# Edge pass of a graph attention layer: three buffers of sums, weights read from the gathered rows, four heads scaled on ScalarE

## What was changed

The buffers of sums go from two to three, and with them the distance between `prep` and `add` on VectorE; the one-hot buffers go from four to six. ScalarE scales four heads instead of three, so VectorE scales four instead of five, and VectorE reads the weights from the 65th columns of the gathered rows in SBUF. The transposed weights then have one reader, and their two PSUM banks give way to one place in a bank that is shared with the transposed scores, with one more wait before it is written.

```diff
--- before.py
+++ after.py
@@ -618,8 +618,9 @@
 GI = (4,) + (8,) * 26 + (4, 4)
 GS = tuple(sum(GI[:j]) for j in range(len(GI) + 1))
 RING = 40
-OR = 4
-HA = 3
+OR = 6
+AB = 3
+HA = 4
 
 
 def phase_gat(nc, K, tab0, oht, pend, pqd, acc):
@@ -669,11 +670,10 @@
         fx = p.sb("fx", [1, H0])
         neg = p.sb("neg", [1, H0])
         ohf = p.sb("ohf", [1, 2, P])
-        psA = [p.ps(f"psA{u}", [P, 2, D]) for u in range(2)]
+        psA = [p.ps(f"psA{u}", [P, 2, D]) for u in range(AB)]
         psD = p.ps("psD", [P, D])
         psM = p.ps("psM", [P, D])
-        psP = [p.ps(f"psP{u}", [P, D]) for u in range(2)]
-        psZ = psM[:, 0:P]
+        psZ = psP = psM[:, 0:P]
         psI = psM[:, P:P + 2]
         psC = psM[:, P + 8:3 * P + 10]
         psF = psD[:, 3 * P + 8:3 * P + 8 + H0]
@@ -780,7 +780,8 @@
             def turn_weights(g):
                 n = H0 * tiles(g)
                 t.wait_ge(pe, g + 1)
-                tens.transpose(psP[g % 2][:, 0:n], pT[0:n, :], K.ident[0:n, 0:n]).then_inc(pt, 1)
+                wait(t, pc, g)
+                tens.transpose(psP[:, 0:n], pT[0:n, :], K.ident[0:n, 0:n]).then_inc(pt, 1)
                 if g:
                     t.wait_ge(fxd, g)
                     t.wait_ge(ohd, g)
@@ -790,10 +791,10 @@
                     tens.matmul(psF, ohf[:, g % 2, :], neg[:], start=False, stop=True).then_inc(ft, 1)
 
             def item(n):
-                u, r = n % 2, n * SUP % RING
+                u, r = n % AB, n * SUP % RING
                 t.wait_ge(ready, n + 1)
                 t.wait_ge(scaled, n + 1)
-                wait(t, added, n - 1)
+                wait(t, added, n - AB + 1)
                 for f in range(2):
                     for h in range(SUP):
                         ins = tens.matmul(psA[u][:, f, 0:HW], oh[:, n % OR, h, :], G[:, r + h, f * HW:(f + 1) * HW],
@@ -843,7 +844,7 @@
                 c.wait_ge(pt, g + 1)
                 for r, o, k in runs(g):
                     ins = sc.activation(G[:, r:r + k, 0:H0 * HC].rearrange("p t (h c) -> p t h c", c=HC)[:, :, :, HD],
-                                        psP[g % 2][:, 0:n].rearrange("p (h t) -> p t h", h=H0)[:, o:o + k, :], ACT.Copy)
+                                        psP[:, 0:n].rearrange("p (h t) -> p t h", h=H0)[:, o:o + k, :], ACT.Copy)
                 ins.then_inc(pc, 1)
 
             def scale(n):
@@ -942,14 +943,12 @@
                                  K.rel[:, n * SUP:(n + 1) * SUP].unsqueeze(2).to_broadcast([P, SUP, P]), ALU.is_equal)
                 if n in GS:
                     v.wait_ge(pc, GS.index(n) + 1)
-                g = next(g for g in range(NG) if GS[g] <= n < GS[g + 1])
-                j = (n - GS[g]) * SUP
-                w = psP[g % 2][:, 0:H0 * tiles(g)].rearrange("p (h t) -> p t h", h=H0)[:, j:j + SUP, 0:HV]
-                x = G[:, r:r + SUP, 0:HV * HC].rearrange("p t (h c) -> p t h c", c=HC)[:, :, :, 0:HD]
-                vv.tensor_tensor(x, x, w.unsqueeze(3).to_broadcast([P, SUP, HV, HD]), ALU.mult).then_inc(ready, 1)
+                x = G[:, r:r + SUP, 0:HV * HC].rearrange("p t (h c) -> p t h c", c=HC)
+                vv.tensor_tensor(x[:, :, :, 0:HD], x[:, :, :, 0:HD], x[:, :, :, HD:HC].to_broadcast([P, SUP, HV, HD]),
+                                 ALU.mult).then_inc(ready, 1)
 
             def add(n):
-                u = n % 2
+                u = n % AB
                 blk = v.value_load(K.blk[0:1, n:n + 1], min_val=0, max_val=NT - 1)
                 if n == 0:
                     v.wait_ge(zero, 1)
@@ -970,7 +969,7 @@
             scans(0)
             carries(0)
             merge(0)
-            for n in range(NIT + 2):
+            for n in range(NIT + AB):
                 for g in range(1, NG):
                     if n == GS[g] - 4:
                         scores(g)
@@ -982,8 +981,8 @@
                         merge(g)
                 if n < NIT:
                     prep(n)
-                if n >= 2:
-                    add(n - 2)
+                if n >= AB:
+                    add(n - AB)
             v.wait_ge(added, NIT)
 
 
```

## What the kernel has to compute

```python
x = x + _L0_gnn_ref(_layernorm(x), edge_index, Ws, Wb, a_w, a_b)     # the part that is changed
...
def _L0_gnn_ref(x, edge_index, Ws, Wb, a_w, a_b):
    v_src, v_tgt = (edge_index[0], edge_index[1])
    for h in range(8):
        Wx = x @ Ws[h] + Wb[h]
        s = Wx[v_tgt] @ a_w[h, :64] + Wx[v_src] @ a_w[h, 64:] + a_b[h]
        s = jax.nn.leaky_relu(s, negative_slope=0.2)
        alpha = _segment_softmax(s, v_tgt, n)
        outs.append(jax.ops.segment_sum(alpha[:, None] * Wx[v_src], v_tgt, num_segments=n))
    return jnp.stack(outs, axis=1).reshape(n, -1)
```

## Baseline

| | before |
|---|---|
| median of three runs | 2622.51 us (2620.9 to 2625.78) |
| the profiled execution, its own time | 2628.19 us |
| its span in the profile | 2626.1 us |
| TensorE busy in the whole span | 2090.7 us (80%) |
| VectorE busy | 1473.1 us (56%) |
| ScalarE busy | 658.1 us (25%) |
| GpSimd busy | 1019.0 us (39%) |
| matmuls of the edge pass (L799), first to last start | 229.0 to 813.9 us |
| gathers of the edge pass (L739), first to last start | 192.7 to 762.1 us |

### Profiler output for the unedited kernel

The page is one execution under the profiler, slowest core; times in us unless marked ns, Lnnn a source line. Parts: engine busy times, 40 slices in busy tenths (PEclk is TensorE's granted clock), DMA queues, the critical chain, the costliest instruction groups (busy, mean ns, idle before and its releaser), DMA issues. The chain is left out here.

```text
span 2626.1 us, 31028 instructions
## 1 busy us (share of the span) xinstructions
PE 2090.7 (80%) x7552; PEld 1228.8 (47%) x7552; DVE 1473.1 (56%) x3452; ACT 658.1 (25%) x2048; POOL 1019.0 (39%) x1082
## 2 busy tenths in 40 slices
PE   3864888888887614309999977789899999999998
PEld 2653666666666612204444422246544444444444
DVE  5447989999998672264454544457673222222253
ACT  1223655565554301230000000024300212121100
POOL 1017777777740003227777777710001111111141
PEclk9887999999996556759999999999899999999999
DMA  5978888888854406577777777786413999999662
GB/s 157 280 285 259 252 248 243 240 245 241 241 150 141 159 0 177 86 242 229 230 229 233 218 209 209 210 281 245 145 32 123 330 340 338 336 342 335 209 237 94
DMA packets 284538, 577.80 MB, mean 220 GB/s; under 512 B 46565, under 2 KB 124613, under 8 KB 281673
## 3 DMA queue, kind: packets, MB, share of 16 engines
q0 software_dynamic: 87136, 303.18, 38.4%
q1 hardware_dynamic: 175827, 234.11, 27.3%
q10 hardware_dynamic: 21462, 39.19, 4.1%
HBM read 476.16 MB, written 101.00 MB: 220 GB/s over the span
## 5 line engine op out<-in xcount | busy, mean ns | idle before, releaser
L1096 PE MATMUL g_psA<-g_G,g_oh 128*128 128x512 f32 x880 | 408.9, 603 | 139.1 <-DVE g_oh L1127 93.8
L799 PE MATMUL g_psA<-g_G,g_oh 128*128 128x261 f32 x1760 | 437.9, 401 | 93.4 <-DVE acc L967 52.1
L1061 POOL DMA_INDIRECT g_G<-tab,src_of_item x440 | 417.0, 948 | 202.5 <-issue 194.6
L739 POOL DMA_INDIRECT g_G<-tab,src_of_item x440 | 420.6, 956 | 158.2 <-issue 100.9
L799 PEld LDWEIGHTS g_psA<-g_G,g_oh 128*128 128x128 f32 x1760 | 330.8, 195 | 164.9 <-DVE g_G L949 95.2
L1096 PEld LDWEIGHTS g_psA<-g_G,g_oh 128*128 128x128 f32 x880 | 159.4, 191 | 366.5 <-issue 361.0
L854 ACT ACTIVATE g_G<-g_G 128x64 f32<-128x64 f32 x1320 | 317.8, 337 | 0.0
L1136 DVE TENSOR_TENSOR acc<-acc,g_psA 128x512 f32 x220 | 151.2, 687 | 281.7 <-PE g_psA L1096 278.1
L2180 PE MATMUL mo_bank<-mo_w,mo_xT 128*128 128x512 f32 x576 | 259.1, 592 | 1.4 <-ACT mo_xT L2242 1.4
L2092 POOL DMA_INDIRECT mo_g<-tab,mo_slot x72 | 68.1, 946 | 490.2 <-PE mo_bank L2195 362.9
L949 DVE TENSOR_TENSOR g_G<-g_G,g_psP 128x640 f32<-128x640 f32 x220 | 178.8, 813 | 5.5 <-ACT g_G L845 5.5
(11 more groups left out here) (381 smaller groups left out, 2626.6 us busy)
## 6 DMA issues: line engine op xcount, KB each, us to landing
mo_w<-in_L_ffn_w SPq DMA_DIRECT2D x216, 512.0 KB, 5.7
ys<-mo_y ACTq DMA_DIRECT2D x72, 256.0 KB, 4.3
fi_rl<-reld POOLq DMA_DIRECT2D x10, 1408.0 KB, 14.3
oht<-fi_oo POOLq DMA_DIRECT2D x10, 1408.0 KB, 10.7
g_G<-tab,src_of_item POOLq DMA_INDIRECT x880, 3.7
g_ot<-oht SPq DMA_DIRECT2D x26, 512.0 KB, 5.3
ys<-sg_zeros SPq DMA_DIRECT2D x24, 512.0 KB, 3.9
g_pen<-pend SPq DMA_DIRECT2D x208, 32.0 KB
```

Of the source, the lines that this page charges most:

```text
L739: q.indirect_dma_start(G[:, j % RING, :], None, tab0, bass.IndirectOffsetOnAxis(K.src[:, j:j + 1], 0)).then_inc(gs[g % 3], 16)
L799: ins = tens.matmul(psA[u][:, f, 0:HW], oh[:, n % OR, h, :], G[:, r + h, f * HW:(f + 1) * HW], start=(h == 0), stop=(h == SUP - 1))
L1061: g.indirect_dma_start(G[:, q, h, :], None, table, bass.IndirectOffsetOnAxis(K.src[:, j:j + 1], 0)).then_inc(got[q], 16)
L1096: ins = nc.tensor.matmul(psA[u][:], oh[:, q % OB, h, :], G[:, q, h, 0:D], start=(h == 0), stop=(h == SUP - 1))
```

## On the chip

Slower: a run takes 0.58% more time than it did.

The changed kernel takes 2643.55 us (median of 11 runs, 2634.0 to 2651.7) beside 2627.81 us for the kernel before (11 runs, 2620.58 to 2636.43): a ratio of 1.0058, with a 95% interval of 1.004 to 1.0076. It is slower, by about 15 us.

A forecast was written before the change was run, and what follows sets the result against it. The edge pass was taken as VectorE-bound, saving 29 + 10 = 39 us, but held back by GpSimd to 20 us plus 5 to 15 of shorter tail; taking 28, 2622.5 - 28 = 2594.5 us, range 2580 to 2611.

The forecast's parts named there:

- VectorE's multiply: Edge pass, VectorE: one head in five removed, 813 ns to 0.68 us, 0.13 us less, 220 x 0.13 = 29 us.
- ScalarE's scalings: Edge pass, ScalarE: two more scalings an item, one every 0.24 us, item from 1.45 to 1.93 us, just under TensorE's 1.99.
- the engine with the least room: Edge pass: GpSimd stands right behind VectorE, 16 gathers at 1.25 us needing 20.0 us of a group's 21.3.
- Both operands now come from SBUF; I expect no change of rate: VectorE's multiply in the edge pass: reading both inputs from SBUF leaves its rate at about 1 ns a column.
- the term 439 x 1.25 = 549 us: GpSimd's gathers in the edge pass: last one at 742 us at best, 20 us earlier, holding back VectorE's 39 us.
- the first item comes out 0.5 us later, which the third buffer should hide: Edge pass, after each group's weights: ScalarE's added scalings delay the first item 0.5 us, hidden by the third buffer.
- the premise that the pass is bound by VectorE: Edge pass: VectorE busy 529 of 585 us; by VectorE alone the pass loses 29 + 10 = 39 us.
- The prediction's way to slower: ScalarE's longer scalings exposed, 1.5 us a group against VectorE's saved 1.0: 28 x 0.5 = 14 us net, 2637 us; slower 0.07.

The follow-up runs named there:

- run 10: Not a kernel or experiment: in "the gathers ended their run 10 us sooner", run is the stretch of gathers and 10 us a time.

## Looking back

### Why the prediction was wrong

The prediction was 2594 us, 28 us faster; measured were 2643.55 us beside 2627.81 for the kernel before, about 15 us slower. A gather in what follows is an indirect DMA that GpSimd issues for one tile of 128 rows; the pass is the edge pass from the first to the last matmul that sums rows.

**What held.** VectorE's multiply fell from 813 to 684 ns as worked out, its busy time from 529 to 493 us in the stretch of 585 us. ScalarE's scalings do follow each other every 0.24 us. GpSimd was indeed the engine with the least room: 439 gathers at 1.25 us, 549 us, in a pass of 585.

**The step that failed first: "Both operands now come from SBUF; I expect no change of rate".** VectorE's rate did not change, GpSimd's did. The prediction looked only at the engine that executes the instruction. A gather issued while VectorE runs an instruction whose two inputs both lie in SBUF is held until that instruction nearly ends: one that started 0.55 us before the end took 1.36 us instead of 0.95, while one started inside the old multiply, with one input in PSUM, took 0.94. Over the whole pass 170 gathers started inside the new multiply and took 1.178 us on average; 133 started inside the old one and took 0.947, none more than 0.954. The mean gather went from 956 to 1049 ns, 440 x 0.093 = 41 us, on the engine that had only 20 us to spare. So the term 439 x 1.25 = 549 us, which the forecast rests on, was too small: with 1.35 us each it is 593, and 593.9 were measured. Reading the weights from the rows, as the only change to the kernel before, made it slower by 0.67% (0.43 to 0.92), with the pass 16.7 us longer.
The Trainium skill, in "SBUF — State Buffer", section "Who interferes with whom", says that a VectorE instruction with two SBUF inputs contends with a GpSimd instruction that reads SBUF; the trace agrees, as each gather reads its list of rows there and is held as above. The same section infers that such a `tensor_tensor` doesn't stall the making of DMA descriptors; the trace times the gather instruction as a whole, so it doesn't show which part of it is held.

**The step that failed second: "the first item comes out 0.5 us later, which the third buffer should hide".** It did come out 0.49 us later at each of 28 boundaries (TensorE started on it 2.29 us after ScalarE's copy of the weights into the rows in place of 1.80), and nothing hid it. The item in question is the last one of the group before, which ScalarE scales behind the new weights. Its scaling lies in a loop: weights, scaling, sums, and back to VectorE, which can't scan the next group's scores before TensorE has worked through its items and turned them. So the premise that the pass is bound by VectorE, and gains what VectorE is spared, failed with it. Four heads on ScalarE as the only change made the kernel slower by 0.32% (0.12 to 0.52), the pass 10.5 us longer, although VectorE had 28 us less to do. Groups of eight items at the full granted clock took 20.7 us on average in place of 20.6; most of the 10.5 us lies in groups in which TensorE's granted clock fell for a while, 14 of 26 where the kernel before has 5, nearly always at TensorE's waits at the boundary. With three buffers of sums in place of two, all else as in the changed kernel, VectorE's wait for sums did shrink, from 53.9 us to 15.5, but its wait for the transposed scores grew from 5.1 to 24.1 us and its wait for gathers from nothing to 34.0; the pass was 598.4 us with two buffers and 597.4 with three. The prediction's way to slower, given 0.07, had this mechanism. That its 14 us come so near the 15 measured is luck: it knew nothing of the held gathers, and four heads alone cost 0.32%, about 8 us.

**The main cause.** The change ran into two limits of nearly the same height, the held gathers and the loop through ScalarE's scaling, and either alone lies above the 585 us that the pass took before; so they didn't add up, and taking one away brought little. The first is a matter of pace: in the changed kernel GpSimd waited only 9.4 us for room, where it had waited 48.9, and its gathers took 593.9 us instead of 569.4. With half of the later gathers left out of the changed kernel the pass took 591.2 us; with the scaling moved ahead of the weights it took 592.5 us, in place of 597.4. With neither limit, that is four heads on ScalarE, the scaling moved, the weights left in PSUM and two buffers of sums, it took 560.6 us, and the kernel was 0.9% faster than before (0.6 to 1.2), 29 us by the medians: about what the prediction had expected of the change itself, and in the way it had expected, as the gathers ended their run 10 us sooner and the tail behind them was 14 us shorter. Neither limit is shown to be the larger: with the gathers held and the scaling moved the pass took 592.5 us, with the gathers free and the scaling not moved 591.2 and 595.4.

**What stays open.** What part the clock has in either limit. In the kernels made slower it is at its lower level more often (10 of 26 groups below 0.95 in the changed kernel and with the weights from the rows alone, 14 with four heads alone, 5 before). No run holds the waits and changes the clock; how much of the loss is the waits themselves and how much the clock is not shown. With the weights from the rows alone the pass took 601.6 us, 4 us more than with the whole change. 3.6 us of that lie behind the last gather, where the tail is 43.1 us instead of 39.5; each kernel's pass is from one trace, and the ratios, 1.0067 and 1.0058, don't differ beyond their intervals. The two kernels with the scaling moved, 592.5 and 560.6 us, differ in the number of buffers too; three buffers with the weights in PSUM and the scaling moved were not run.

### What to carry to other kernels

Moving an operand from PSUM to SBUF is not free even where VectorE's own time stays the same: if GpSimd issues gathers beside it, look at how much slack they have, and count how many would start inside an instruction with two SBUF inputs (here 170 of 440 inside the multiply). Work shifted to an engine with idle time costs nothing only if no other engine waits for it; here ScalarE was 57% busy in the pass and yet 0.5 us more in that one place was paid 28 times, while the same work placed earlier, in its wait, made the shift pay. When one limit is removed and nothing moves, look for a second one of equal height before giving up the first explanation. And compare groups at the same granted clock: the mean of a pass mixes what the edit costs with how often the clock fell.

### What the runs showed of the hardware

- A gather (indirect DMA issued by GpSimd) takes 0.947 us when undisturbed. If it starts while VectorE runs a multiply with both inputs in SBUF, it takes longer by the time left of that multiply less 0.13 us: with 0.42 us left 0.29 us more, with 0.55 us left 0.41 us more. Of the 120 gathers of the changed kernel that had more than 0.2 us left, 119 follow this (less 0.116 to 0.136 us); the other started 8 ns behind the multiply's start and was not held. The multiply is hardly held in turn: its median was 685 ns with both inputs in SBUF and 681 ns with one in PSUM, and the 108 of 220 that started while a gather ran took 684 ns on average, like the others.
- It shows in the kernel before too, on a small scale: 33 of its 440 gathers took more than 1.0 us, and 32 of them started inside an instruction with both inputs in SBUF, mostly the one-hot of 0.41 us.
- With four heads on ScalarE as the only change, a group of the same work took 20.67 us at a granted clock of 1.00 and 22.10 us at 0.92. In 14 of 15 cases the clock fell in the second of two waits of TensorE, about 1.4 and 1.6 us with some 3 us of matmuls between them, or within 1.5 us behind it.
